# The last four steps of a gated attention kernel in their own order, with the last batch's tail in two halves

### What does this kernel compute?

```python
xn = layernorm(x)
scores = (xn @ QK) @ xn.T / sqrt(128)
s = (softmax(scores) @ xn) @ VO
wg, wu, wd = w_gate / 127, w_up / 127, w_down / 127      # integers, 384 hidden units
g = silu((silu(xn @ wg.T) * (xn @ wu.T)) @ wd.T)
out = x + s * g
```

### Which lines change?

The loop stays; the four steps behind it are no longer written out by the common function. Each engine gets a list of its own for them. In batch 15 the attention is computed for 256 rows at a time, into `front_ps` and `gate_ps`; the VO product goes half by half into the two score banks, the gating into the halves of `sgT`, the transposes back into `up_ps` and `front_ps`, and the final adds follow half by half. The down product keeps `ffn_ps`. The store was in halves already. The lists of ScalarE and VectorE are cut here to their ends.

```diff
         back_done, scaled_done, final_done = sem("back_done"), sem("scaled_done"), sem("final_done")
         last_done = sem("last_done")
+        av_half_done, av_hi_half_ready, av_lo_half_ready = (
+            sem("av_half_done"), sem("av_hi_half_ready"), sem("av_lo_half_ready"))
+        attn_half_done, sgT_half_done, back_half_done = (
+            sem("attn_half_done"), sem("sgT_half_done"), sem("back_half_done"))
+        LAST = BATCHES - 1
+        HALF = T // 2
+        halves = [slice(h * HALF, (h + 1) * HALF) for h in range(2)]
+        av_ps = [front_ps, gate_ps]
+        back_ps = [up_ps, front_ps]
...
             with eng.Fori(1, PAIRS - 1) as pair:
                 for p in range(2):
                     step(pair * 2 + p, pair, p)
-            for b in range(BATCHES - 2, BATCHES + 2):
-                step(b, b // 2, b % 2)
...
             run_steps(pool, step)
+            xv_lo_part(LAST - 2, 1)
+            h_part(LAST - 2, 1, 2)
+            h_part(LAST - 2, 1, 1)
+            centre(LAST, 1)
+            variance_plus_eps(LAST, 1)
+            inverse_deviation(LAST)
+            normalise(LAST, 1)
+            add_x(LAST - 3)
+            h_part(LAST - 1, 0, 1)
+            xv_hi_part(LAST - 1, 0)
+            h_part(LAST - 1, 0, 0)
+            xv_lo_part(LAST - 1, 0)
+            h_part(LAST - 1, 0, 2)
+            xv_hi_part(LAST, 1)
+            h_part(LAST, 1, 0)
+            h_part(LAST, 1, 1)
+            add_x(LAST - 2)
+            xv_lo_part(LAST, 1)
+            h_part(LAST, 1, 2)
+            add_x(LAST - 1)
...
+            def attend_half(half):
+
+                if half == 0:
+                    pe.wait_ge(xv_lo_ready, BATCHES)
+                    pe.wait_ge(av_lo_ready, BATCHES - 1)
+                else:
+                    pe.wait_ge(h_done[HT - 1], BATCHES)
+                for i in (2 * half, 2 * half + 1):
+                    pe.wait_ge(probsT_lo_ready[i], BATCHES)
+                s, p = halves[half], (BATCHES - 1) % 2
+                for k in range(TILES):
+                    done = product(av_ps[half][:, :HALF], [(xv_hi[p][:, k, :], probsT_hi[p][:, k, s]),
+                                                           (xv_hi[p][:, k, :], probsT_lo[p][:, k, s]),
+                                                           (xv_lo[p][:, k, :], probsT_hi[p][:, k, s])],
+                                   start=k == 0, stop=k == TILES - 1)
+                done.then_inc((av_half_done, av_done)[half], 1)
+
+            def project_vo_half(half):
+                for i in (half, half + 2):
+                    pe.wait_ge(exp_done[i], BATCHES)
+                if half == 0:
+                    pe.wait_ge(av_lo_half_ready, 1)
+                else:
+                    pe.wait_ge(av_lo_ready, BATCHES)
+                s = halves[half]
+                product(score_ps[half][:, :HALF], [(vo_hi[:, :], av_hi[:, s]), (vo_hi[:, :], av_lo[:, s]),
+                                                   (vo_lo[:, :], av_hi[:, s])]).then_inc((attn_half_done, attn_done)[half], 1)
+
+            def turn_back_half(half):
+                if half == 0:
+                    pe.wait_ge(h_done[HT - 1], BATCHES)
+                    pe.wait_ge(sgT_half_done, 1)
+                else:
+                    pe.wait_ge(av_lo_half_ready, 1)
+                    pe.wait_ge(sgT_done, BATCHES)
+                for k in range(TILES // 2):
+                    i = 2 * half + k
+                    done = nc.tensor.transpose(back_ps[half][:, k * P:(k + 1) * P], sgT[:, i * P:(i + 1) * P], ident[:, :])
+                done.then_inc((back_half_done, back_done)[half], 1)
...
             run_steps(pe, step)
+            attend(LAST - 2, 1, 3)
+            scores(LAST - 1, 0, 3)
+            gate_up(LAST - 1, 0, 2)
+            down(LAST - 2, 1, 0)
+            down(LAST - 2, 1, 1)
+            turn_x(LAST, 1)
+            down(LAST - 2, 1, 2)
+            turn_probs(LAST - 1, 1)
+            scores(LAST - 1, 0, 2)
+            turn_probs(LAST - 1, 0)
+            project_q(LAST, 1)
+            project_vo(LAST - 2)
+            gate_up(LAST, 1, 0)
+            turn_probs(LAST - 1, 2)
+            turn_back(LAST - 2)
+            scores(LAST, 1, 1)
+            turn_probs(LAST - 1, 3)
+            scores(LAST, 1, 0)
+            gate_up(LAST, 1, 1)
+            down(LAST - 1, 0, 0)
+            attend(LAST - 1, 0, 0)
+            attend(LAST - 1, 0, 1)
+            turn_probs(LAST, 1)
+            down(LAST - 1, 0, 1)
+            attend(LAST - 1, 0, 2)
+            attend(LAST - 1, 0, 3)
+            scores(LAST, 1, 3)
+            down(LAST - 1, 0, 2)
+            turn_probs(LAST, 0)
+            scores(LAST, 1, 2)
+            gate_up(LAST, 1, 2)
+            project_vo(LAST - 1)
+            turn_probs(LAST, 3)
+            turn_probs(LAST, 2)
+            turn_back(LAST - 1)
+            attend_half(0)
+            down(LAST, 1, 0)
+            down(LAST, 1, 1)
+            attend_half(1)
+            down(LAST, 1, 2)
+            project_vo_half(0)
+            project_vo_half(1)
+            turn_back_half(0)
+            turn_back_half(1)
...
+            def av_part_half(half):
+                if half == 0:
+                    act.wait_ge(attn_done, BATCHES - 1)
+                    act.wait_ge(av_half_done, 1)
+                else:
+                    act.wait_ge(av_done, BATCHES)
+                s = halves[half]
+                nc.scalar.activation(av_hi[:, s], av_ps[half][:, :HALF], ACT.Copy,
+                                     scale=AV_SCALE).then_inc((av_hi_half_ready, av_hi_ready)[half], 1)
...
+            tanh_gate(LAST, 2)
+            probsT_part(LAST, 1, 3)
+            probsT_part(LAST, 1, 2)
+            scale_rows(LAST - 1, 0)
+            h_part(LAST, 1, 2)
+            av_part_half(0)
+            av_part_half(1)
+            tanh_ffn(LAST)
...
+            def av_part_half(half):
+                if half == 0:
+                    dve.wait_ge(av_hi_half_ready, 1)
+                else:
+                    dve.wait_ge(av_hi_ready, BATCHES)
+                s = halves[half]
+                nc.vector.scalar_tensor_tensor(out=av_lo[:, s], in0=av_ps[half][:, :HALF], scalar=AV_SCALE,
+                                               in1=av_hi[:, s].bitcast(F32), op0=ALU.mult,
+                                               op1=ALU.subtract).then_inc((av_lo_half_ready, av_lo_ready)[half], 1)
+
+            def times_attention_half(half):
+                dve.wait_ge(gT_done, BATCHES)
+                if half == 0:
+                    dve.wait_ge(attn_half_done, 1)
+                else:
+                    dve.wait_ge(attn_done, BATCHES)
+                s = halves[half]
+                nc.vector.tensor_tensor(sgT[:, s], score_ps[half][:, :HALF], gT[:, s],
+                                        ALU.mult).then_inc((sgT_half_done, sgT_done)[half], 1)
+
+            def final_half(half):
+                if half == 0:
+                    dve.wait_ge(recip_done, BATCHES)
+                    dve.wait_ge(back_half_done, 1)
+                else:
+                    dve.wait_ge(back_done, BATCHES)
+                for k in range(TILES // 2):
+                    i = 2 * half + k
+                    s = slice(i * D, (i + 1) * D)
+                    done = nc.vector.scalar_tensor_tensor(out=x_all[:, BATCHES - 1, s], in0=back_ps[half][:, k * D:(k + 1) * D],
+                                                          scalar=recip[1][:, i:i + 1], in1=x_all[:, BATCHES - 1, s],
+                                                          op0=ALU.mult, op1=ALU.add)
+                done.then_inc(last_done, 1)
...
             run_steps(dve, step)
-
-
-            dve.wait_ge(back_done, BATCHES)
-            dve.wait_ge(recip_done, BATCHES)
-            for i in range(TILES):
-                s = slice(i * D, (i + 1) * D)
-                last = nc.vector.scalar_tensor_tensor(out=x_all[:, BATCHES - 1, s], in0=ffn_ps[:, s],
-                                                      scalar=recip[1][:, i:i + 1], in1=x_all[:, BATCHES - 1, s],
-                                                      op0=ALU.mult, op1=ALU.add)
-                if i % (TILES // 2) == TILES // 2 - 1:
...
+            row_max(LAST, 1, 2)
+            probsT_part(LAST, 1, 0)
+            times_attention(LAST - 1)
+            gate(LAST, 2)
+            probsT_part(LAST, 1, 3)
+            times_up(LAST, 2)
+            probsT_part(LAST, 1, 2)
+            av_part_half(0)
+            av_part_half(1)
+            gate_ffn(LAST)
+            times_attention_half(0)
+            reciprocal(LAST, 1)
+            times_attention_half(1)
+            final_half(0)
+            final_half(1)
```

More of the change, by code:

```diff
@@ L203, in inverse_deviation, with centre @@
                 nc.gpsimd.tensor_tensor(rstd[:, :], var_eps[:, :], minus_half[:, :], ALU.pow).then_inc(rstd_done, 1)
-            def layernorm(n, p):
-                variance_plus_eps(n, p)
```

(85 more changed lines are left out.)

### What does the profiler show before the change?

One profiled execution on the slowest core, in us unless ns is written; L12 is line 12 of the kernel. 1 busy time (PEld: TensorE's weight loads), 2 busy tenths in 40 slices (PEclk: granted clock), 3 DMA queues, 4 the chain that ended last, 5 costly groups with the idle time before them and its releaser, 6 DMA issues.

```text
span 243.1 us, 4070 instructions
## 1 busy us (share of the span) xinstructions
PE 225.0 (93%) x1152; PEld 183.4 (75%) x1152; DVE 210.4 (87%) x458; ACT 183.0 (75%) x418; POOL 165.6 (68%) x166
## 2 busy tenths in 40 slices
PE   0578999999999999999999999999999999999873
PEld 0447788888888888888888888888888888888651
DVE  2568999898989989898989989898999989897832
ACT  2438686978979696987979696987979696997830
POOL 3515594958688695958689595858779595855540
PEclk9999999999999999999999999999999999999996
DMA  6600000000301012010301012010401010011011
GB/s 175 202 0 0 0 4 0 18 29 1 129 0 43 0 50 79 0 43 0 129 0 43 0 46 83 0 43 0 129 0 43 0 43 0 0 46 44 0 43 43
DMA packets 5735, 9.19 MB, mean 38 GB/s; under 512 B 608, under 2 KB 1760, under 8 KB 5728
## 3 DMA queue, kind: packets, MB, share of 16 engines
q1 hardware_dynamic: 5728, 9.11, 11.1%
HBM read 4.92 MB, written 4.19 MB: 37 GB/s over the span
## 4 chain that ended last, share of the span: by engine, by line
PE 90%; DVE 5%; ACT 1%; DMA 1%; issue 1%; POOL 1%; DVEq 0%
PE front_ps L268 23%; PE score_ps L268 18%; PE ffn_ps L268 13%; PE probsT_ps L304 11%; PE gate_ps L268 9%; PE up_ps L268 9%; PE ffn_ps L355 3%; PE front_ps L276 3%; DMA x_all<-in_x 1%; DVE act_g L545 1%; DVE sgT L561 1%; DVE neg_max L539 1%; DVE xT_lo L516 1%; DVE gT L556 1%; DVE h L552 1%
## 5 line engine op out<-in xcount | busy, mean ns | idle before, releaser
L233 POOL TENSOR_TENSOR h_lo<-h,h_hi 128x512 fp32r<-128x512 f32 x48 | 61.2, 1290 | 49.8 <-ACT h_hi L419 49.8
L539 DVE TENSOR_REDUCE neg_max<-score_ps 128x1 f32<-128x512 f32 x64 | 43.4, 681 | 4.2 <-PE score_ps L268 4.2
L434 ACT ACTIVATE probs<-score_ps,neg_max 128x512 f32<-128x512 f32 x64 | 44.4, 707 | 0.0
L534 DVE TENSOR_TENSOR probsT_lo<-probsT_ps,probsT_hi 128x512 fp32r<-128x512 f32 x64 | 43.7, 683 | 0.0
L445 ACT ACTIVATE tanh_g<-gate_ps 128x512 f32<-128x512 f32 x48 | 29.0, 604 | 16.8 <-PE up_ps L268 16.8
L304 PE MATMUL probsT_ps<-ident,probs 128*128 128x128 f32 x256 | 38.3, 273 | 1.4 <-ACT probs L434 1.4
L439 ACT ACTIVATE probsT_hi<-probsT_ps 128x512 fp32r<-128x512 f32 x64 | 38.8, 606 | 0.1
L304 PEld LDWEIGHTS probsT_ps<-ident,probs 128*128 128x128 f32 x256 | 31.2, 141 | 8.4 <-ACT probs L434 2.0
L545 DVE SCALAR_TENSOR_TENSOR act_g<-tanh_g,gate_ps 128x512 f32<-128x512 f32 x48 | 32.8, 684 | 3.5 <-ACT tanh_g L445 3.0
L429 ACT ACTIVATE scaled<-ffn_ps,recip 128x128 f32<-128x128 f32 x60 | 17.1, 370 | 24.4 <-PE ffn_ps L355 24.4
L552 DVE TENSOR_TENSOR h<-up_ps,act_g 128x512 f32<-128x512 f32 x48 | 32.9, 686 | 0.6
(11 more groups left out here) (69 smaller groups left out, 510.3 us busy)
## 6 DMA issues: line engine op xcount, KB each, us to landing
x_all<-in_x SPq DMA_DIRECT2D x16, 256.0 KB, 2.7
out_dram<-x_all SPq DMA_DIRECT2D x15, 256.0 KB, 2.0
out_dram<-x_all SPq DMA_DIRECT2D x2, 128.0 KB, 1.7
wg_i<-in_w_gate_t SPq DMA_DIRECT2D x1, 192.0 KB, 3.1
wu_i<-in_w_up_t SPq DMA_DIRECT2D x1, 192.0 KB, 3.2
wd_i<-in_w_down_t SPq DMA_DIRECT2D x1, 192.0 KB, 3.6
qk_f<-in_qk SPq DMA_DIRECT2D x1, 64.0 KB, 2.4
vo_f<-in_vo SPq DMA_DIRECT2D x1, 64.0 KB, 3.3
```

The lines of the kernel that those rows point to most:

```text
L233: nc.gpsimd.tensor_tensor(h_lo[p][j][:, :], h[j][:, :], h_hi[p][j][:, :].bitcast(F32), ALU.subtract).then_inc(h_lo_ready[j], 1)
L434: nc.scalar.activation(probs[i][:, :], score_ps[i % 2][:, :], ACT.Exp, bias=neg_max[p][:, i:i + 1], accum_out=row_sum[p][:, i:i + 1]).then ...
L534: nc.vector.tensor_tensor(probsT_lo[p][:, :, s], probsT_ps[i % 2][:, :].rearrange("p (k t) -> p k t", k=TILES), probsT_hi[p][:, :, s].bitc ...
L539: nc.vector.tensor_reduce(neg_max[p][:, i:i + 1], score_ps[i % 2][:, :], AX.X, ALU.max, negate=True).then_inc(max_done[i], 1)
```

### How fast was the old version?

| | |
|---|---|
| measured time, median (lowest to highest) of 3 runs | 245.78 us (245.11 to 245.93) |
| span of the profiled execution, first to last instruction | 243.1 us |
| TensorE / VectorE / ScalarE / GpSimd busy | 93% / 87% / 75% / 68% |
| TensorE busy from 150 to 225 us | 75.0 of 75.0 us |
| TensorE busy from 230 to 235, from 235 to 243.1 us | 4.91 of 5.00, 2.52 of 8.10 us |
| waits of TensorE after 200 us | 2.6 us of `ffn_ps` for VectorE's `gT` (two waits), 0.8 us of `ffn_ps` for VectorE's `sgT` |
| chain that ended last | TensorE 90%, VectorE 5%, ScalarE, GpSimd and DMA 1% each |

### What was expected?

TensorE was taken as the bound until shortly before the end, then the serial tail behind the last down product. Savings of 1.8 (tail) + 0.8 (order) = 2.6 us gave 243.2 us, range 242.2 to 244.8.

### Faster or slower?

Change in run time: -0.97%.

The changed kernel took 242.94 us (median; 242.57 to 243.67) beside 245.44 us (245.09 to 245.93) of the kernel before in the same comparison. The ratio is 0.9903, with a 95% interval from 0.9884 to 0.9922: faster by 2.5 us between the medians. The profiled execution has a span of 240.8 us, and 243.1 before. The median span fell less, from 242.9 (ten executions) to 241.15 us (four).

A forecast was written before the change was run, and what follows sets the result against it.

The forecast's parts named there:

- the tail's term: Serial tail behind the last down product: about 2.2 us instead of 3.97 from the gated FFN result, 1.8 us saved.
- The tail's sum: From gated FFN result to last add: halved gating about 1.0, transposes hidden, adds 1.13; about 2.2 instead of 3.97 us.
- The first two transposes: In batch 15's tail: they hide behind the second half of the gating, adding no time to the path.
- The two halves with the reciprocal in between: Gating in batch 15's tail: two 256-wide halves at 0.42 and a reciprocal at 0.17, about 1.0 us together.
- The order's term: Reordered last steps, TensorE from 225 to 230 us: about 0.8 us net won of 1.15 us idle.
- a subtraction on GpSimd: Before the last down product: the last hidden tile still needs it (two took 2.53 us), so some waits stay.
- the halved attention: Batch 15's attention matmuls on TensorE: halving them adds a few starts, put at 0.1 to 0.2 us.
- the store behind it stays as long: Last store, behind the final adds: its length is unchanged, because its second half still goes last.

### Why was the prediction right, and where its steps were not?

The forecast was 243.2 us from 1.8 us saved in the tail behind the last down product and 0.8 us of TensorE's waits; 242.94 were measured. The number and the tail's term held, but not all of the way there did, and in part they held by luck. Up to the last add the traces show 3.01 us won, not 2.6; the store behind it then took 0.7 us longer in the trace, and about as much was won outside the span, which no step had named.

**The main cause is the tail of the last batch in halves and in banks of its own.** With it alone, and the last steps in their old order, the kernel took 243.15 us beside 245.56, a ratio of 0.9908 (0.9891 to 0.9924), where the whole change has 0.9903 (0.9884 to 0.9922). From the last down product to the last add both take 3.60 us, and the kernel before 5.32. In the old order the last add so came 1.84 us earlier than before (239.13 against 240.97); of that kernel's gain of 2.4 us in the time, about 0.7 lie outside the span. Banks of their own without any halves were not tried, so what either is worth alone is not shown.

**The tail's sum.** It was put at about 2.2 us from the gated FFN result to the last add, by halves of 0.42; 2.25 were measured, with halves of 0.42 and 0.39, instead of 3.97. Two errors in it cancelled. The first two transposes were to hide behind the second half of the gating; they ended 0.18 us after it, and VectorE waited 0.28 us for them. The two halves with the reciprocal in between, put at about 1.0, overlapped and took 0.84. The reason for the saving was right: VO no longer waits for the gated result and its bank, and its last matmul ends 0.21 us before that result. The Trainium skill ("PSUM — Partial Sum Buffer", the summary of rules for kernel authors) advises a different bank for what a matmul writes while another engine reads. The traces fit that advice, though the wait itself is the program's own: in one bank VO started 0.14 us behind the last reading of it, in its own bank it started 234.18 - 235.71 = 1.53 us before. The sum had no step for TensorE's clock: before, it fell to half during the last four transposes, which took 0.97 us; in the changed kernel's trace they run at the full clock. What that is worth by itself was not measured.

**What the halves are worth.** With VO, gating and transposes at full width in banks of their own, VO could not begin until all of the attention was split into its parts; it ended at 236.01 us, and the last add came 0.78 us later than in the changed kernel. The time, 242.91 us, was none the less that of the changed kernel, so a worth of these halves in the time is not shown. With the attention at full width behind two down products, the first of these waited 1.2 us for ScalarE to empty its bank, and the time, 243.78 us, was 0.84 us higher, with intervals that barely overlap.

**The order's term was mis-sized, and then lost.** It was put at 0.8 us out of 1.15 us of idle time, because a subtraction on GpSimd was to keep TensorE waiting and the halved attention was to cost 0.1 to 0.2 us. In the trace TensorE's waits in that stretch vanish altogether, and the last down product ends 1.29 us earlier. No wait of TensorE there ended with GpSimd, and the halves of the attention cost no extra: 2.74 us in two halves and 2.81 in one piece. But against the old order with the same tail the time is only 0.2 us lower, with overlapping intervals, though the last add ends 1.17 us earlier (237.96 against 239.13). In the profiled execution the step "the store behind it stays as long" is what failed: 2.84 us from the last add to the end, against 2.13 before and 2.17 in the old order with the same tail. Both halves of the last store landed 2.4 us after their issue instead of 1.7, with a 16 KB packet of the instruction queue beside them. Only the fastest two of the four executions are as short as this one (240.8 us); the other two have spans of 241.5 and 241.9 us at a lower mean clock (0.992 and 0.994, against 0.999 and 0.996), and were not traced. So the order's saving is shown up to the last add, and mostly not behind it. With forty empty waits at its start the changed kernel took 242.40 us beside 245.50, a ratio of 0.9865 (0.9849 to 0.9880) that lies clear under the old order's; but the old order was not run with these waits, and why they help is not shown. By itself, with a full-width tail, the new order gained nothing inside the span (median 243.1 us against 242.9).

**A part of the gain that no step named.** The time exceeds the span from the first to the last instruction by 2.53 us (median) before, and by 1.78 with the change; 0.7 to 0.8 of the 2.5 us between the medians lie there. The new order with a full-width tail shows it too (1.80), and its 0.66 us are all of this kind; with VO, gating and transposes at full width in their own banks it was 2.2 us. That it hangs on a code packet which the kernel before fetches behind its end is not borne out: with forty empty waits ahead the packet was gone from there in the one trace, and the median excess stayed at 2.58 us. Its cause is open.

### What carries over to other kernels?

When the last item of a pipeline has nothing left to overlap with, give each product of its tail a bank of its own, so that it can run before the result it is multiplied with is ready, and cut an item in halves where a trace shows an engine waiting for the whole of it; here that was the attention. A hole that an engine's list leaves open is filled only by work that is ready then: here half of the attention was, and a reordered list with whole items waited for another bank instead. Follow a saving from the last instruction on to the end of the store and to the measured time, for gains of one or two microseconds can be lost or found there.

### What did the runs show of the hardware?

The clock of TensorE, in the kernel before (with four transposes at the full clock from its chain) and then in the changed one (the granted clock is the number ahead of the DMA share, 0.50 being 1.2 GHz and 1.00 being 2.4 GHz):

```profile
239.00:240.00 1.00, 0.80 (x4) 0.40 (x3) 0.16 (x1) 0.00 (x0) 0.00 (x0) 0.54 0.00 0
```

```profile
231.49 0.66 PE ffn_ps L355 x4
```

```profile
236.00:238.00 2.00, 0.80 (x4) 0.40 (x4) 1.68 (x7) 0.00 (x0) 0.00 (x0) 1.00 0.05 14
```

Before, after waits of 1.5 and 0.8 us in the tail, the clock fell at about 239.1 us (a mean of 0.54 over that microsecond), during the last transposes: four took 0.97 us, and 0.66 at the full clock some 7 us earlier. Where it fell ahead of them, at about 238.6 us in the new order with a full-width tail (a mean of 0.78 from 238 to 239 us), they took 1.13. In the changed kernel's trace the transposes were done by 237.1 us, and the clock was still full.

A store was slower where a 16 KB packet of the instruction queue started while it was under way. Two stores of 256 KB, the same one in the changed kernel and in the changed kernel with forty empty waits ahead:

```profile
L177 SPq DMA_DIRECT2D out_dram<-x_all x1: 357/357/357, 213.0 to 213.0; - x1
...
DMA to landing us min/median/max: 2.0/2.0/2.0
```

```profile
L177 SPq DMA_DIRECT2D out_dram<-x_all x1: 356/356/356, 213.0 to 213.0; - x1
...
DMA to landing us min/median/max: 3.6/3.6/3.6
```

In the first the packet starts 2.5 us behind the issue, in the second 0.6. In the eight traces six of the 120 stores of 256 KB had a packet start 0.6 to 1.4 us behind their issue; these took 3.4 to 3.8 us to land, all the others 2.0. Of the last stores of 128 KB, the four with a packet beside them took 2.1 to 2.5 us, the other twelve 1.7. So from the last add to the end it was 2.84 and 2.9 us in the two traces with a packet there, and 2.1 to 2.2 in the other six. No run moved the packet alone, and how it slows a store is not shown. The Trainium skill ("Runtime: NRT & Kernel Launch", Instruction fetch mechanics) says that each engine's instruction memory is refilled in blocks of 16 KiB and that the cost is mostly hidden. The packets of 16 KB agree with the block; what was not hidden here is the longer store beside one.
